# Score matmuls and transposes of probabilities in two runs in place of alternating, in a cross-attention layer in fp32

## The chip, the core and the metric

The kernel runs on one core of a Trainium2 chip. A core has TensorE (matrix products and transposes, with a queue of weight loads beside its matmuls), VectorE, ScalarE, GpSimd and SyncE (which issues DMAs here). The metric is the time of one execution on the device in microseconds (us); lower is better. Several runs are compared by their median.

## The reference

One layer of cross-attention in fp32. There are 32 sequences of 512 rows and, for each, a context of 77 rows, all 512 wide; 16 heads of 64 columns each.

```python
xs = layernorm(state, ln_gamma, ln_beta)          # 32 x 512 x 512
xc = layernorm(context, ln_gamma, ln_beta)        # 32 x  77 x 512
q = split_heads(xs @ Wq + bq)                     # 16 heads of 64
k = split_heads(xc @ Wk + bk)
v = split_heads(xc @ Wv + bv)
scores = jnp.einsum('bhqd,bhkd->bhqk', q, k) / 8
attn = jax.nn.softmax(scores, axis=-1)
o = jnp.einsum('bhqk,bhkd->bhqd', attn, v)        # heads side by side: 32 x 512 x 1024
out = o @ Wo + bo + state
```

## The kernel before

Every fp32 product is made of three passes: each operand is split into a rounded high part and a low remainder, and high x high, high x low and low x high are summed in the same PSUM bank (`three_passes`, lines 38 to 40). VectorE, ScalarE and GpSimd make the parts.

A first stage, some 260 us long, prepares the weights and projects the context of all sequences to keys and values, which go to DRAM. The second stage, `attend`, is the rest of the span. It loops over the 32 sequences (`batch`, one pass of a hardware loop, the first and last written out apart), and in each over eight steps p = 0 to 7. A step takes care of several pairs of heads at once, each in another phase; a pair fills the 128 rows of the array with two heads of 64:

- the queries of pair p are projected (`project_queries`, 12 matmuls of 512 columns);
- the pair of one step earlier (`one`) gets its scores: `score`, line 991, 12 matmuls S, four tiles of 128 query rows by three passes. An S loads 128 columns of `q_s` as weights and streams the 154 columns of `k_s` (two heads of 77 keys). Tiles 0 and 1 go to one bank (half 0), tiles 2 and 3 to another (half 1);
- the pair of two steps earlier (`two`) has its probabilities transposed: `transpose_prob`, line 1004, eight transposes T, two heads by four tiles. A T loads 77 columns of `prob` as weights and streams the 128 columns of the identity. Head 0 goes to bank 4, head 1 to bank 5;
- the pair of three steps earlier (`three`) is multiplied with its values (`weigh_values`, six matmuls of 512 columns).

In steps p = 3 to 6 four transposes of the next sequence's x follow (line 953). In step p = 2 the output projection of the sequence before follows the scores: four tiles of 24 matmuls (`output_tile`), which take turns in two banks, so that tile 2 waits until VectorE has added the residual to tile 0 and so emptied its bank (`add_residual`, line 802, `o_out`).

The other engines answer step by step. VectorE takes the maxima of each half as soon as its scores are there (`maxima`, line 776), ScalarE the exponentials (`exponentials`, line 896, eight of them), VectorE the reciprocals, GpSimd the division (line 694). Of the transposed probabilities ScalarE writes the high part (`probs_high`, line 907) and VectorE the low one (`probs_low`, line 788).

The order on every engine is the order in which the code is written out; semaphores tie the engines together. TensorE's waits around the change are these: the first S of a step waits for `q_lo` (its queries) and `exp_ready` (its bank is read), the seventh for `exp_ready` of the other bank; the first T waits for `probs_ready` (the division is done) and `pT_lo` (its bank is read), the fifth for `pT_lo` of the other bank. The first and the last pass aside, S and T come out of `scores_and_transposes` alone. In the drain at the end of the kernel, `scores` and `transpose_probs` are called apart.

Of the kernel before, what the change touches and what calls it, by code (L numbers as in the profile page):

```python
# [559 lines left out]
def attend(nc, sem, sb, banks, g):  # L560
    B, S, D, KEYS = g["B"], g["S"], g["D"], g["KEYS"]
    DH, PAIRS, DC, QT, W2 = g["DH"], g["PAIRS"], g["DC"], g["QT"], g["W2"]
# [12 lines left out]
    with ExitStack() as st:  # L575
# [366 lines left out]
        def _(pe):  # L942
# [34 lines left out]
            def score(b, p, n, first):  # L977

                j = PAIRS * b + p
                t, way = n // 3, n % 3  # L980
                h = t // 2
                if n == 0:
                    pe.wait_ge(q_lo, j + 1)
                    if p == 0:
                        pe.wait_ge(kb_split, 4 * b + 2)
                    if p == KEYS_EARLY:
                        pe.wait_ge(kb_split, 4 * b + 4)
                if n % 6 == 0 and not (first and p == 0):
                    pe.wait_ge(exp_ready, 2 * j + h - 1)
                q_part, k_part = ((0, 0), (0, 1), (1, 0))[way]  # L990
                mm = nc.tensor.matmul(ps_s[h][:, (t % 2) * W2:(t % 2 + 1) * W2], q_s[:, p % 2, q_part, t * P:(t + 1) * P],  # L991
                                      k_s[:, k_part, p, :], start=way == 0, stop=way == 2)
                if n % 6 == 5:
                    mm.then_inc(scores_ready, 1)

            def transpose_prob(b, p, n, first):

                j = PAIRS * b + p
                a, t = n // QT, n % QT
                if n == 0:  # L1000
                    pe.wait_ge(probs_ready, 2 * j + 2)
                if t == 0 and not (first and p == 0):
                    pe.wait_ge(pT_lo, 2 * j + a - 1)
                mm = nc.tensor.transpose(ps_pT[a][0:KEYS, t * P:(t + 1) * P], prob[:, p % 2, t, a, :], ident[:, :])  # L1004
                if t == QT - 1:
                    mm.then_inc(probs_transposed, 1)

            def scores(b, p, first):
                for n in range(3 * QT):
                    score(b, p, n, first)  # L1010

            def transpose_probs(b, p, first):
                for n in range(2 * QT):
                    transpose_prob(b, p, n, first)

            def scores_and_transposes(b, p, b2, p2, first):


                ahead = QT
                for n in range(3 * QT):  # L1020
                    score(b, p, n, first)
                    if n >= ahead:
                        transpose_prob(b2, p2, n - ahead, first)

            def weigh_values(b, p, first):
                j = PAIRS * b + p
# [31 lines left out]
            def batch(b, first, last):  # L1058
                for p in range(PAIRS):

                    one, two, three = (None if first and p < lag else (b - (p < lag), (p - lag) % PAIRS) for lag in (1, 2, 3))
                    if p < 7 and not (first and p == 0):
                        project_queries(b, p, first)
                    if p == 2 and not first:
                        weigh_values(*three, first)
                    if two:
                        scores_and_transposes(*one, *two, first)
                    elif one:
                        scores(*one, first)
                    if 3 <= p < 3 + DC and not last:  # L1070
                        transpose_x(b + 1, p - 3, first)
                    if p == 6:
                        project_queries(b, 7, first)
                    if p != 2 and three:
                        weigh_values(*three, first)
                    if p == 2 and not first:
                        for t in range(QT):
                            output_tile(b - 1, t, range(PAIRS), False)
# [47 lines left out]
```

## Time and profile before

| | |
|---|---|
| median of 3 runs | 2648.66 us (2644.74 to 2648.7) |
| profiled execution, span from the first to the last instruction | 2645.4 us |
| TensorE matmul, busy | 2595.3 us (98%) |
| TensorE weight load, busy | 2181.8 us (82%) |
| VectorE, busy | 1695.9 us (64%) |
| ScalarE, busy | 1274.4 us (48%) |
| GpSimd, busy | 805.8 us (30%) |
| mean granted TensorE clock | 0.997 of full speed |

The page of the profile names one execution. PE is TensorE's matmul queue, PEld its weight loads, DVE is VectorE, ACT ScalarE, POOL GpSimd. Matmuls are pipelined: the ends of their rows are modelled and overlap the next rows, so the distance from one start to the next tells the pace, not the duration. Idle time in brackets is that of the engine before the instruction, with the one that ended it.

### The profile page before, as it was taken

What the parts mean: (1) busy time and instruction counts of PE and PEld (TensorE: products, weight loads), DVE (VectorE), ACT (ScalarE), POOL (GpSimd) and SP (SyncE); (2) the same over time, 40 slices, a digit from 0 to 9 for tenths busy, and PEclk for the clock granted to TensorE, in tenths of its full rate; (3) what the DMA queues carried; (4) which work ended last, traced back from release to release, by engine and by line L of the source; (5) the groups of instructions that cost most, each with busy time, mean ns of one, the idle gap of its engine ahead of it and who ended that gap; (6) DMA issues with size and microseconds to landing.
All of it is one profiled execution on the core that took longest, in us unless ns stands there. A gap on an engine that the chain in (4) does not pass through costs nothing.

```text
span 2645.4 us, 45678 instructions
## 1 busy us (share of the span) xinstructions
PE 2595.3 (98%) x14352; PEld 2181.8 (82%) x14352; DVE 1695.9 (64%) x3368; ACT 1274.4 (48%) x5247; POOL 805.8 (30%) x824
## 2 busy tenths in 40 slices
PE   7999899999999999999999999999999999999999
PEld 5887788888888888888888888888888888888887
DVE  6323766666766666666676666666676666666654
ACT  3221544444555444444555544444455544444454
POOL 2000332333332333233332333233333233333332
PEclk9999999999999999999999999999999999999999
DMA  6332211111111111111111111111111111111101
GB/s 223 119 124 88 67 49 50 57 57 50 45 41 51 57 57 41 57 57 57 37 49 44 57 57 43 55 57 57 44 46 44 52 57 57 41 57 57 57 13 37
DMA packets 103546, 156.61 MB, mean 59 GB/s; under 512 B 38848, under 2 KB 38848, under 8 KB 103520
## 3 DMA queue, kind: packets, MB, share of 16 engines
q1 hardware_dynamic: 94880, 135.30, 15.9%
q10 hardware_dynamic: 8640, 20.98, 2.0%
q8 instruction: 15, 0.25, 0.0%
q14 instruction: 11, 0.09, 0.0%
HBM read 101.72 MB, written 54.53 MB: 59 GB/s over the span
## 4 chain that ended last, share of the span: by engine, by line
PE 74%; DVE 11%; issue 3%; ACT 2%; DVEq 0%; POOL 0%; ACTq 0%; POOLq 0%
PE bank L38 19%; PE bank L40 18%; PE bank L39 18%; PE bank L991 10%; PE bank L1004 8%; DVE x_stats L128 3%; DVE k_s L759 3%; PE bank L953 2%; ACT prob L896 1%; DVE q_s L769 1%; DVE k_s L763 1%; DVE pT_s L788 1%; DVE o_s L793 1%; DVE o_out L802 1%; ACT pT_s L907 1%
## 5 line engine op out<-in xcount | busy, mean ns | idle before, releaser
L694 POOL TENSOR_TENSOR prob<-prob,recip 128x308 f32<-128x308 f32 x512 | 358.1, 702 | 1444.3 <-DVE recip L783 1439.2
L896 ACT ACTIVATE prob<-bank,neg_max 128x77 f32<-128x77 f32 x2048 | 633.7, 334 | 170.0 <-DVE neg_max L776 170.0
L884 ACT ACTIVATE q_s<-bank,bq_c 128x512 fp32r<-128x512 f32 x256 | 176.0, 688 | 960.8 <-PE bank L40 935.5
L991 PEld LDWEIGHTS bank<-k_s,q_s 128*128 128x128 f32 x3072 | 513.2, 191 | 27.1 <-DVE q_s L769 4.4
L991 PE MATMUL bank<-k_s,q_s 128*128 128x154 f32 x3072 | 506.1, 298 | 3.8 <-DVE q_s L769 3.6
L896 ACT ACTIVATION_READ_ACCUMULATOR prob<-bank,neg_max 128x1 f32 x2048 | 438.1, 214 | 0.0
L38 PE MATMUL bank<-wo_s,o_s 128*128 128x512 f32 x1024 | 410.6, 401 | 16.9 <-DVE o_out L802 16.9
L776 DVE TENSOR_REDUCE neg_max<-bank 128x4 f32<-128x308 f32 x512 | 243.9, 477 | 273.2 <-PE bank L991 271.6
L38 PE MATMUL bank<-x_s,wq_s 128*128 128x512 f32 x1024 | 411.9, 402 | 3.1 <-POOL x_s L167 2.7
L39 PE MATMUL bank<-x_s,wq_s 128*128 128x512 f32 x1024 | 406.2, 397 | 0.0
L40 PE MATMUL bank<-x_s,wq_s 128*128 128x512 f32 x1024 | 406.0, 397 | 0.0
L39 PE MATMUL bank<-wo_s,o_s 128*128 128x512 f32 x1024 | 404.5, 395 | 0.0
L40 PE MATMUL bank<-wo_s,o_s 128*128 128x512 f32 x1024 | 404.3, 395 | 0.0
L1004 PE MATMUL bank<-ident,prob 128*77 128x128 f32 x2048 | 399.8, 274 | 3.7 <-DVE pT_s L788 3.7
L788 DVE TENSOR_TENSOR pT_s<-bank,pT_s 77x512 fp32r<-77x512 f32 x512 | 327.9, 680 | 65.5 <-ACT pT_s L907 65.5
L1004 PEld LDWEIGHTS bank<-ident,prob 128*77 128x77 f32 x2048 | 304.4, 149 | 4.1 <-issue 3.9
L907 ACT ACTIVATE pT_s<-bank 77x512 fp32r<-77x512 f32 x512 | 278.9, 608 | 2.4 <-PE bank L1004 2.4
L38 PEld LDWEIGHTS bank<-wo_s,o_s 128*128 128x128 f32 x1024 | 192.2, 188 | 74.0 <-DVE o_out L802 29.9
L38 PEld LDWEIGHTS bank<-x_s,wq_s 128*128 128x128 f32 x1024 | 193.3, 189 | 57.8 <-POOL x_s L167 10.6
L40 PEld LDWEIGHTS bank<-wo_s,o_s 128*128 128x128 f32 x1024 | 192.1, 188 | 46.9
L39 PEld LDWEIGHTS bank<-x_s,wq_s 128*128 128x128 f32 x1024 | 194.3, 190 | 43.9
L40 PEld LDWEIGHTS bank<-x_s,wq_s 128*128 128x128 f32 x1024 | 192.8, 188 | 45.6
(89 smaller groups left out, 3724.2 us busy)
## 6 DMA issues: line engine op xcount, KB each, us to landing
x_in<-in_x SPq DMA_DIRECT2D x32, 1024.0 KB, 5.4
x_bo<-in_x SPq DMA_DIRECT2D x32, 1024.0 KB, 5.7
out<-o_out SPq DMA_DIRECT2D x128, 256.0 KB, 2.0
v_scratch<-v_st ACTq DMA_DIRECT2D x20, 512.0 KB, 3.6
k_scratch<-k_st ACTq DMA_DIRECT2D x40, 256.0 KB, 2.0
k_in<-k_scratch SPq DMA_DIRECT2D x32, 308.0 KB, 3.1
v_in<-v_scratch SPq DMA_DIRECT2D x32, 308.0 KB
c_n<-in_ctx SPq DMA_DIRECT2D x20, 256.0 KB, 3.1
```

What stands on the lines that cost most here:

```text
L38: nc.tensor.matmul(out, s_hi, m_hi, start=first, stop=False)
L39: nc.tensor.matmul(out, s_hi, m_lo, start=False, stop=False)
L40: return nc.tensor.matmul(out, s_lo, m_hi, start=False, stop=last)
L128: nc.vector.bn_stats(g["x_stats"][:, t, :], g["x_in"][:, t, :]).then_inc(g["x_stats_done"], 1)
L694: pool.tensor_tensor(pr, pr, rc[:, :, None].to_broadcast([P, 4, KEYS]), ALU.mult).then_inc(probs_ready, 1)
L776: nc.vector.tensor_reduce(neg_max[:, p % 2, 2 * h:2 * h + 2, :].rearrange("p t a -> p (t a)"), ps_s[h][:, 0:2 * W2].rearrange("p (t k) -> ...
L788: nc.vector.tensor_tensor(pT_s[:, p % 2, a, 1, :], ps_pT[a][0:KEYS, :], pT_s[:, p % 2, a, 0, :].bitcast(F32), ALU.subtract).then_inc(pT_lo, 1)
L884: nc.scalar.activation(q_s[:, p % 2, 0, :], ps_proj[Q_BANK[p]][:, :], ACT.Identity, bias=bq_c[:, p:p + 1]).then_inc(q_hi, 1)
L896: last = nc.scalar.activation(prob[:, p % 2, t, a, :], ps_s[h][:, n * KEYS:(n + 1) * KEYS], ACT.Exp, bias=neg_max[:, p % 2, t, a:a + 1], a ...
L907: nc.scalar.activation(pT_s[:, p % 2, a, 0, :], ps_pT[a][0:KEYS, :], ACT.Copy).then_inc(pT_hi, 1)
L991: mm = nc.tensor.matmul(ps_s[h][:, (t % 2) * W2:(t % 2 + 1) * W2], q_s[:, p % 2, q_part, t * P:(t + 1) * P], k_s[:, k_part, p, :], start=w ...
L1004: mm = nc.tensor.transpose(ps_pT[a][0:KEYS, t * P:(t + 1) * P], prob[:, p % 2, t, a, :], ident[:, :])
```

## The change

In each step that has both, the last seven score matmuls no longer take turns with the transposes: all 12 S are issued, then all eight T. The two functions that are called are those of the drain and are not changed.

```diff
             def scores_and_transposes(b, p, b2, p2, first):
 
 
-                ahead = QT
-                for n in range(3 * QT):
-                    score(b, p, n, first)
-                    if n >= ahead:
-                        transpose_prob(b2, p2, n - ahead, first)
+                scores(b, p, first)
+                transpose_probs(b2, p2, first)
```

On TensorE in the loop over sequences, step p = 2, just ahead of the output projection, the queue before reads as follows (`bank2` and `bank3` hold scores, `bank4` and `bank5` transposed probabilities; in brackets the semaphores that a row waits for):

```order
L991 MATMUL bank2<-k_s,q_s 128x154 [waits exp_ready]
L991 MATMUL bank2<-k_s,q_s 128x154 x4
...
L1004 MATMUL bank4<-ident,prob 77x128 [waits pT_lo,probs_ready]
L991 MATMUL bank2<-k_s,q_s 128x154
L1004 MATMUL bank4<-ident,prob 77x128
L991 MATMUL bank3<-k_s,q_s 128x154 [waits exp_ready]
...
L1004 MATMUL bank5<-ident,prob 77x128 [waits pT_lo]
...
L38 MATMUL bank1<-wo_s,o_s 128x512 [waits o_lo]
```

Five S stand ahead of the first T; from there on T and S alternate, and a T is last. The same place in the changed kernel:

```order
L991 MATMUL bank2<-k_s,q_s 128x154 [waits exp_ready]
L991 MATMUL bank2<-k_s,q_s 128x154 x5
L991 MATMUL bank3<-k_s,q_s 128x154 [waits exp_ready]
L991 MATMUL bank3<-k_s,q_s 128x154 x5
...
L1004 MATMUL bank4<-ident,prob 77x128 [waits pT_lo,probs_ready]
L1004 MATMUL bank4<-ident,prob 77x128 x3
L1004 MATMUL bank5<-ident,prob 77x128 [waits pT_lo]
L1004 MATMUL bank5<-ident,prob 77x128 x3
...
L38 MATMUL bank1<-wo_s,o_s 128x512 [waits o_lo]
```

Seven S have moved ahead of the first T, the sixth S (the last one into `bank2`) no longer has a T in front of it, and the wait of the seventh S now stands ahead of the waits of the T. The rows behind are the same, and the other engines' queues are unchanged.

## Rows read from the trace of the kernel before

**Rows 1.** Page, busy us (share of the span) and instructions by engine.
```profile
PE 2595.3 (98%) x14352; PEld 2181.8 (82%) x14352; DVE 1695.9 (64%) x3368; ACT 1274.4 (48%) x5247; POOL 805.8 (30%) x824
```
**Rows 2.** Waits of TensorE, whole span: line waited for, us, times, longest.
```profile
PE bank L38 <- DVE o_out L802: 16.9, 30, 0.6
...
PE bank L1004 <- DVE pT_s L788: 3.7, 1, 3.7
...
PE bank L991 <- ACT prob L896: 0.3, 1, 0.3
```
**Rows 3.** Groups of the page, line 1004: count, busy us, mean ns, idle before.
```profile
L1004 PE MATMUL bank<-ident,prob 128*77 128x128 f32 x2048 | 399.8, 274 | 3.7 <-DVE pT_s L788 3.7
```
**Rows 4.** Timeline of weight loads, one step from 1202.87: start, us, instruction.
```profile
1202.87 0.75 PEld L991 LDWEIGHTS bank<-k_s,q_s 128*128 128x128 f32 x5
1203.54 0.15 PEld L1004 LDWEIGHTS bank<-ident,prob 128*77 128x77 f32 x1
1203.62 0.19 PEld L991 LDWEIGHTS bank<-k_s,q_s 128*128 128x128 f32 x1
1203.72 0.15 PEld L1004 LDWEIGHTS bank<-ident,prob 128*77 128x77 f32 x1
...
1204.84 0.15 PEld L1004 LDWEIGHTS bank<-ident,prob 128*77 128x77 f32 x1
1204.91 0.19 PEld L38 LDWEIGHTS bank<-pT_s,v_s 77*128 77x128 f32 x1
```
**Rows 5.** Timeline of weight loads in the drain: six S in a run.
```profile
2609.66 0.74 PEld L991 LDWEIGHTS bank<-k_s,q_s 128*128 128x128 f32 x6 [0.37 <-DVE q_s L769]
```
**Rows 6.** Timelines of loads and matmuls in the drain: eight T in a run.
```profile
2616.28 1.03 PEld L1004 LDWEIGHTS bank<-ident,prob 128*77 128x77 f32 x8
2617.27 0.19 PEld L38 LDWEIGHTS bank<-wo_s,o_s 128*128 128x128 f32 x1
...
2616.51 1.04 PE L1004 MATMUL bank<-ident,prob 128*77 128x128 f32 x8
```
**Rows 7.** Windows of TensorE: stretch, us, busy (instructions), granted clock, DMA share, GB/s.
```profile
2612.60:2615.80 3.20, 3.20 (x9) 0.50 0.01 3
300.00:2600.00 2300.00, 2283.14 (x12940) 1.00 0.16 50
2616.40:2617.30 0.90, 0.90 (x10) 1.00 0.00 0
```
**Rows 8.** Timeline of TensorE between output tiles 1 and 2, step p = 2.
```profile
1235.62 0.40 PE L39 MATMUL bank<-wo_s,o_s 128*128 128x512 f32 x1
1235.86 0.39 PE L40 MATMUL bank<-wo_s,o_s 128*128 128x512 f32 x1
1236.81 0.50 PE L38 MATMUL bank<-wo_s,o_s 128*128 128x512 f32 x1 [0.56 <-DVE o_out L802]
1237.15 0.39 PE L39 MATMUL bank<-wo_s,o_s 128*128 128x512 f32 x1
```
**Rows 9.** Timelines of VectorE and ScalarE in the same step.
```profile
1223.88 0.48 DVE L776 TENSOR_REDUCE neg_max<-bank 128x4 f32<-128x308 f32 x1 [2.05 <-PE bank L991]
...
1225.53 0.47 DVE L776 TENSOR_REDUCE neg_max<-bank 128x4 f32<-128x308 f32 x1
...
1236.10 0.66 DVE L802 TENSOR_TENSOR o_out<-bank,x_bo 128x512 f32<-128x512 f32 x1
...
1226.04 0.33 ACT L896 ACTIVATE prob<-bank,neg_max 128x77 f32<-128x77 f32 x1 [0.31 <-DVE neg_max L776]
```
**Rows 10.** Timeline of TensorE in the stretch of half clock, drain.
```profile
2613.20 0.63 PE L38 MATMUL bank<-pT_s,v_s 77*128 77x512 f32 x1
2613.63 0.63 PE L39 MATMUL bank<-pT_s,v_s 77*128 77x512 f32 x1
```

## The prediction

> **What bounds the kernel now.** I read the shares of the engines first. TensorE's matmuls cover 98% of the span, against 64% for VectorE and 48% for ScalarE [rows 1]. A busy share of TensorE alone proves little, since its ends are modelled, so the second view is what TensorE waits for. Only one entry repeats: 30 waits of 0.56 us (16.9 us together) for an `o_out` of VectorE [rows 2]. The wait of a score for ScalarE's exponentials occurs once, 0.3 us; that of a transpose for VectorE's `pT_s` once, 3.7 us. So almost everywhere the end is set by the pace at which TensorE gets through its own queue, and the question is what a score S and a transpose T cost in that queue, next to each other and among their own kind.
>
> The third view answers that: the weight loads of one step in order of time. A matmul needs its load ahead of it, and the next load starts when the matmul before it has begun, so distances between starts of loads are the pace, not the durations. In the alternating part the pattern is regular [rows 4]: from the load of a T to the next load 0.07 us, from the load of an S to the next 0.11 us. A pair costs 1.30 / 7 = 0.186 us (1203.54 to 1204.84, seven pairs). My reading: an S has a long load (128 columns) and a short matmul, a T a short load (77 columns) and a long matmul, so beside each other the long load runs beside the long matmul and the short one beside the short one.
>
> The kernel before also shows each kind alone, in the drain at its end:
> - six S in a run: their loads take 0.74 us, a single one 0.19, so (0.74 - 0.19) / 5 = 0.11 us from one to the next [rows 5]. No loss against the 0.11 in the mix: the load sets that pace.
> - eight T in a run: matmuls (1.04 - 0.27) / 7 = 0.11 us apart; the loads from the second one on follow at the same pace, for the load after the run stands at 2617.27, 0.76 us and seven distances behind the first matmul at 2616.51 [rows 6]. So a T among its kind costs 0.109 us, not 0.07: its short load has only its own long matmul to run beside, and the matmul sets the pace.
>
> **The change part by part.** Nothing is added or removed: 12 S and 8 T in a step before and after, and VectorE, ScalarE, GpSimd and SyncE keep their order. T was issued 2048 times [rows 3], 256 runs of eight, of which two are the drain's. So 254 steps are changed.
>
> *One step on TensorE.* Before, from the first S load to the load behind the last T: 1204.91 - 1202.87 = 2.04 us [rows 4]: 0.67 to the first T, 1.30 for seven pairs, 0.07 for the last T. After: 0.67 for the same first five S; seven further S by 0.11 = 0.77 to 0.78; the first T follows an S as it does today, so 0.07 for it; seven T by 0.109 = 0.76. Sum 2.28 us. The step grows by 0.24 us (0.23 to 0.25 with the rounding of the rows), and what grows is seven T by 0.036. What follows the run is not changed, since today too a T stands last.
>
> *What the first T costs* is not shown: no row has a T behind a run of S. From below it is 0.07, as behind a single S; from above 0.11, as inside a run. I take 0.07, the nearer row, for the neighbour ahead is an S in both. The other end adds 0.04 us a step.
>
> *The step ahead of the output projection* (p = 2) is different. There TensorE works off output tiles 0 and 1 and then stands until VectorE has added tile 0 (`o_out`): 1235.86 to 1236.81 to 1237.15 is 1.29 us where two matmuls take 0.47, so 0.82 us are lost [rows 8]. That happens 30 times. Its end is set by a chain of VectorE and ScalarE: the first maxima wait 2.05 us for the score matmul, the second follow on VectorE's own queue, ScalarE waits 0.31 us for these, and from there the queue runs through to `o_out` at 1236.10 [rows 9]. The chain hangs on the sixth S. That S has one T less ahead of it now and comes 0.07 us earlier. TensorE arrives at the wait 0.24 later, the chain ends 0.07 earlier, and 0.82 is more than the sum of both. So in these 30 steps the cost is absorbed and 0.07 us gained. If the cover were gone, they would cost 0.24 us each like the others.
>
> *Waits.* The first T's wait (probabilities divided, `pT_s` of the pair before) had seven S queued behind it and now has none; the seventh S's wait for the exponentials now stands ahead of all eight T. Both found their semaphore up but for the single entries of rows 2, and both waiters reach it later relative to what they wait for, or as early as 0.07 us before with steps over 6 us long, so I cost them at nothing. T's readers on ScalarE get the last T 0.24 us later, but stand behind eight exponentials of the next pair in ScalarE's queue, whose second half begins only at 1226.04 [rows 9], so they don't notice. In the first pass the 3.7 us wait can now be filled with seven S: at most 0.8 us gained once, ignored.
>
> *Sum.* 254 - 30 = 224 steps, less the one of the first pass with its wait = 223, by 0.24 = 53.5 us; 30 by -0.07 = -2.1 us. Together +51.4 us. On the span of 2645.4 that makes 2696.8. The page gives the profiled execution by its span; the median of the runs is 2648.66, 3.3 above. 2648.7 + 51.4 = **2700 us**, 1.9% slower.
>
> *A rule against the reading.* By my reading a load runs beside the matmul of the load ahead of it, in either order of kinds [rows 4, 6]. The Trainium skill (TensorE: Matmul & The Clock Gate, "The mechanism") says that a weight load overlaps with a running matmul only where their row groups differ. All 128 rows are in use here, so by that rule load and matmul would add up, in any order, and the sum would be zero. The distances 0.07 against 0.109 for the same T speak against it here.
>
> **Rivals.**
> 1. *Order does not matter (no change).* If a T in a run kept 0.07, the step would stay at 2.04 us and only the 30 earlier chains would remain: 2648.7 - 2 = 2647 us. For it: T stands alone only in the drain, where the neighbours are output matmuls. Against it: seven distances of 0.109 in that row [rows 6], under full clock (PEclk 1.00 from 2616.40 to 2617.30 [rows 7]).
> 2. *Faster.* The twelfth S comes 0.51 us earlier relative to the first (seven T by 0.073 no longer ahead of it). If the second maxima, and with them the chain to `o_out`, waited for it, the 30 stalls would shrink by 0.51 us each, 15 us: 2633 us, provided that T in a run costs 0.07. It decides only below 0.07 + 15 / (223 x 7) = 0.08 us for such a T. Against it: the second maxima follow the queue ahead of them without a gap [rows 9], and 0.109.
> 3. *Much slower through the clock.* The stretch from 2612.60 to 2615.80 was granted 0.50, the 1.2 GHz level [rows 7], and a matmul of 512 columns took 0.43 us there instead of 0.23 [rows 10]; TensorE had waited several times just before (0.37 us ahead of the scores in rows 5). One such stretch of eight matmuls costs 1.6 us. If the run of T let the clock fall once a batch, 32 of them cost 51 us more: 2751 us. Against it: the run of T in the drain has full clock, and from 300 to 2600 the mean is 1.00, though steps p = 3 to 6 already put four transposes of x behind the last T [rows 7]. The Trainium skill (TensorE: Matmul & The Clock Gate, "Part 4: PE-mode transpose") says that transposes don't count as activity for the clock in the way of matmuls. By that rule this rival gains; the windows of rows 7 don't bear it out, as the row of the lone run stands at 1.00.
>
> **How the numbers follow.** Forecast 2700 with 0.88; rival 1 0.05; rival 2 0.03; rival 3 0.03; the rest 0.01 is slower by less. The forecast's own range: below, 0.23 a step, and 0.03 less if the last T of a run gives something back: 223 x 0.20 - 2 = 43, 2691. Above, first T at 0.11 (0.28 a step) and no absorption at p = 2: 253 x 0.28 = 71, 2719. Range 2690 to 2720. Faster or slower means by over 0.2% (5.3 us), about what a measurement can tell from no change: faster 0.03, same 0.05, slower 0.92.
>
> **What would show it.** In the profile after: loads in a step at 0.11 throughout the S run, the second T's load 0.07 behind the first (0.11 would be the upper end), then 0.11; first S load to the load behind the last T 2.28 us; the 30 waits for `o_out` down from 0.56 us to about 0.25; no new repeated wait on TensorE; granted clock unchanged. T loads 0.07 apart in the run, waits for `o_out` that grow, or a granted clock below 1.00 in mid-span would make the forecast wrong.

## The result: 2.2% slower

The changed kernel takes 2704.99 us (median of 4 runs, 2704.34 to 2705.74), the kernel before, run beside it, 2647.3. The ratio is 1.0218, 95% interval 1.0204 to 1.0233. The forecast was 2700 with a range from 2690 to 2720. Time and direction came as forecast; one of its steps did not, and it shows below.

The profiled execution has a span of 2703.9 us, 58.5 more than before. The engines' shares in the page of the changed kernel (before: [rows 1]):

```profile
PE 2664.7 (99%) x14352; PEld 2250.8 (83%) x14352; DVE 1740.6 (64%) x3368; ACT 1270.9 (47%) x5247; POOL 754.7 (28%) x824
```

VectorE is 45 us busier and GpSimd 51 us less, though neither has another instruction or another order. That was not forecast.

**One step.** Weight loads of the changed kernel in a step p = 3 (start, us, instruction; rows of the same kind merged), to be read against [rows 4]:

```profile
1502.12 1.53 PEld L991 LDWEIGHTS bank<-k_s,q_s 128*128 128x128 f32 x12
1503.57 0.88 PEld L1004 LDWEIGHTS bank<-ident,prob 128*77 128x77 f32 x8
1504.41 0.47 PEld L953 LDWEIGHTS bank<-ident,x_n 128*128 128x128 f32 x4
```

From the first S load to the load behind the last T it takes 1504.41 - 1502.12 = 2.29 us, where it took 2.04. The eight T take 1504.41 - 1503.57 = 0.84 us, which is 0.07 for the first and seven times 0.11.

**The wait ahead of output tile 2** (matmuls, step p = 2), to be read against [rows 8]:

```profile
1487.63 0.39 PE L40 MATMUL bank<-wo_s,o_s 128*128 128x512 f32 x1
1488.25 0.50 PE L38 MATMUL bank<-wo_s,o_s 128*128 128x512 f32 x1 [0.23 <-DVE o_out L802]
1488.58 0.39 PE L39 MATMUL bank<-wo_s,o_s 128*128 128x512 f32 x1
```

0.95 us from the first to the third of these starts in place of 1.29. In the waits of TensorE's matmuls the 30 entries of [rows 2] have gone from 16.9 to 6.9 us:

```profile
PE bank L38 <- DVE o_out L802: 6.9, 30, 0.2
```

**Where the pass grew.** The distance from the first S load of a step to that of the next, mean over the 30 passes of the loop (us):

| step p | 0 | 1 | 2 | 3 | 4 | 5 | 6 | 7 | pass |
|---|---|---|---|---|---|---|---|---|---|
| before | 6.12 | 7.50 | 27.93 | 6.54 | 6.52 | 6.55 | 6.56 | 6.25 | 73.97 |
| after | 6.74 | 7.78 | 27.87 | 6.79 | 6.77 | 6.81 | 6.79 | 6.36 | 75.91 |
| difference | +0.62 | +0.27 | -0.05 | +0.25 | +0.25 | +0.25 | +0.23 | +0.11 | +1.94 |

30 x 1.94 = 58 us. Six steps are as forecast; against the 0.24 of the forecast p = 0 has 0.38 too much and p = 7 has 0.13 too little. A column of the table runs to the first S of the next step, so that of p = 7 holds the first projection of the next sequence. Loads of step p = 0 after the change:

```profile
1535.63 1.53 PEld L991 LDWEIGHTS bank<-k_s,q_s 128*128 128x128 f32 x12
1537.34 0.43 PEld L1004 LDWEIGHTS bank<-ident,prob 128*77 128x77 f32 x4 [0.17 <-DVE pT_s L788]
1537.93 0.43 PEld L1004 LDWEIGHTS bank<-ident,prob 128*77 128x77 f32 x4 [0.17 <-DVE pT_s L788]
1538.33 0.19 PEld L38 LDWEIGHTS bank<-pT_s,v_s 77*128 77x128 f32 x1
```

The first and the fifth T wait for `pT_s` of the pair before. The first stands 0.36 us behind the last S in place of 0.11, the fifth 0.31 behind the fourth in place of 0.11. This wait repeats in every pass, and it doesn't stand in the list of the matmuls' waits, where the modelled ends hide it; it stands in the list of the loads' waits of the changed kernel:

```profile
PEld bank L1004 <- DVE pT_s L788: 9.7, 58, 0.2
```

and the same list of the kernel before has an entry that is gone after the change:

```profile
PEld bank L38 <- POOL x_s L167: 10.6, 32, 0.4
```

In the stretch of p = 7 that projection used to wait for GpSimd's subtraction for `x_s` (a load of its matmuls 0.52 us behind the one ahead of it in place of 0.23; the load behind it followed after 0.11, so some 0.16 us were lost). TensorE now gets there later, and the wait is gone: a second place that absorbs the longer step.

The new wait of p = 0 begins at the end of step p = 6. VectorE casts four chunks of x (line 160), and GpSimd subtracts the first two of them (line 167). Timelines of VectorE and GpSimd before:

```profile
1498.10 1.42 DVE L160 CAST x_s<-x_in 128x512 fp32r<-128x512 f32 x4
...
1498.59 4.38 POOL L167 TENSOR_TENSOR x_s<-x_in,x_s 128x512 fp32r<-128x512 f32 x2 [1.21 <-DVE x_s L160]
```

and after:

```profile
1528.32 3.60 DVE L160 CAST x_s<-x_in 128x512 fp32r<-128x512 f32 x4
...
1528.82 2.82 POOL L167 TENSOR_TENSOR x_s<-x_in,x_s 128x512 fp32r<-128x512 f32 x2 [0.96 <-DVE x_s L160]
```

The first subtraction alone, before and after:

```profile
1498.59 2.67 POOL L167 TENSOR_TENSOR x_s<-x_in,x_s 128x512 fp32r<-128x512 f32 x1 [1.21 <-DVE x_s L160]
...
1528.82 1.40 POOL L167 TENSOR_TENSOR x_s<-x_in,x_s 128x512 fp32r<-128x512 f32 x1 [0.96 <-DVE x_s L160]
```

Before, the casts took 1.42 us and the subtractions 4.38; after, the casts 3.60 and the subtractions 2.82. One of the two engines stands while the other works, and the change turned round which: before, the casts were the short ones in 31 of 32 sequences, after it in one of 32. The Trainium skill (SBUF — State Buffer, "Who interferes with whom") says that a cast of VectorE in its two-port mode and a GpSimd instruction need the same pair of ports, and that whichever issues first holds it for its whole length. The trace agrees that one of them stands: the third and fourth cast took 1.5 us each in place of 0.42, GpSimd's first subtraction 1.40 in place of 2.67. Which of them issued first the rows don't show, for in both kernels GpSimd's row starts 0.17 us ahead of that of the third cast. VectorE is 2.2 us late behind this, and with it the maxima, the exponentials, `probs_high` and `probs_low` of step p = 7, whose `pT_s` the T of p = 0 wait for.

### The profile page after: what moved, and what is told of

The parts are those of the page before. It is cut to its first block, busy times and chain, and to the rows that moved or that the text cites. A ratio compares the mean times of both kernels' runs of the same rounds, so it can differ in the third digit from the quotient of the medians.

```text
span 2703.9 us, 45678 instructions
## 1 busy us (share of the span) xinstructions
PE 2664.7 (99%) x14352; PEld 2250.8 (83%) x14352; DVE 1740.6 (64%) x3368; ACT 1270.9 (47%) x5247; POOL 754.7 (28%) x824
## 4 chain that ended last, share of the span: by engine, by line
PE 75%; DVE 10%; issue 3%; ACT 2%; DVEq 0%; POOL 0%; ACTq 0%; POOLq 0%
PE bank L38 18%; PE bank L39 18%; PE bank L40 18%; PE bank L991 11%; PE bank L1004 8%; DVE x_stats L128 3%; DVE k_s L759 3%; PE bank L953 2%; ACT prob L896 1%; DVE q_s L769 1%; DVE k_s L763 1%; DVE pT_s L788 1%; DVE o_s L793 1%; DVE o_out L802 1%; ACT pT_s L907 1%
## 5 line engine op out<-in xcount | busy, mean ns | idle before, releaser
L991 PEld LDWEIGHTS bank<-k_s,q_s 128*128 128x128 f32 x3072 | 383.4, 192 | 26.8 <-DVE q_s L769 4.0
L991 PE MATMUL bank<-k_s,q_s 128*128 128x154 f32 x3072 | 375.9, 272 | 3.8 <-DVE q_s L769 3.5
L1004 PE MATMUL bank<-ident,prob 128*77 128x128 f32 x2048 | 272.9, 275 | 3.2 <-DVE pT_s L788 2.7
L1004 PEld LDWEIGHTS bank<-ident,prob 128*77 128x77 f32 x2048 | 224.8, 148 | 13.1 <-DVE pT_s L788 9.7
```

## Theories

*Theory.* A T behind another T costs 0.036 us more than a T behind an S, because its short load then has a long matmul beside it; seven of these a step are most of the result, and the meeting of casts and subtractions is a separate effect of some 10 us. *Rivals:* the cost comes from S in a run or from T behind all S; S and T beside each other are faster as such, whatever each takes; the waits of p = 0 come from the new order itself.

## Experiments

**Half as many neighbours.** In the changed kernel:

```diff
-                scores(b, p, first)
-                transpose_probs(b2, p2, first)
+                for n in range(6):
+                    score(b, p, n, first)
+                for m in range(4):
+                    transpose_prob(b2, p2, 2 * m, first)
+                    transpose_prob(b2, p2, 2 * m + 1, first)
+                    if m < 3:
+                        score(b, p, 6 + 2 * m, first)
+                        score(b, p, 7 + 2 * m, first)
```

> Six S, then in turn two T and two S, two T last: four places where a T follows a T in place of seven. Theory (a T that follows a T costs 0.036 us more, since its matmul and not its load sets the pace): the step grows by 4 x 0.036 = 0.145 us over 2.04, 223 steps of that less 2 us give +30 us over 2647, 2677 us; up to 7 more if VectorE and GpSimd meet at the casts as in the changed kernel. Rival (the cost comes from the first T standing behind all S, or from S in a run): a step nearly as long as in the changed kernel, 2695 to 2705.

Measured: 2671.46 us, 1.009 of the kernel before (1.0073 to 1.0106). Loads of a step:

```profile
1485.91 0.87 PEld L991 LDWEIGHTS bank<-k_s,q_s 128*128 128x128 f32 x6
1486.69 0.22 PEld L1004 LDWEIGHTS bank<-ident,prob 128*77 128x77 f32 x2
1486.87 0.30 PEld L991 LDWEIGHTS bank<-k_s,q_s 128*128 128x128 f32 x2
1487.10 0.22 PEld L1004 LDWEIGHTS bank<-ident,prob 128*77 128x77 f32 x2
```

Two T take 1486.87 - 1486.69 = 0.18 us, 0.07 and 0.11, two S 0.23. The step is 1488.09 - 1485.91 = 2.18 us long by the load behind the last T, as expected. The total is 5 us under what was expected, since p = 7, with its wait absorbed, did not grow (6.26 us). The casts of this kernel take 0.42 us each, as in the kernel before. The rival falls: S in runs of six and two cost what they always do.

**Casts ahead of the subtractions.** In the changed kernel GpSimd waits for all four casts. (The line also serves VectorE's own subtractions, which stand behind the casts anyway; their first starts 0.13 us later, counted from the first cast, than in the kernel before.)

```diff
-        eng.wait_ge(g["x_rounded"], g["DC"] * b + c + 1)
+        eng.wait_ge(g["x_rounded"], g["DC"] * b + g["DC"])
```

> The changed kernel, with GpSimd's two subtractions for x_s held until all four casts of VectorE are done. Theory (in step p = 0 the first and the fifth T wait for pT_s because two casts stood 1.1 us each behind GpSimd's subtractions, which had not happened in the kernel before): casts back to 0.42 us, the first T of p = 0 0.11 us behind the last S in place of 0.36, the fifth 0.11 in place of 0.31; 0.45 us less in p = 0, at most 0.2 us back in p = 7 where a projection waits for the subtraction; 31 passes: 2695 us (2690 to 2699). Rival (the wait in p = 0 comes from the new order of S and T itself): no change, 2705.

Measured: 2695.03 us, 1.0182 (1.0165 to 1.0199). VectorE's casts, GpSimd's subtractions and the loads of p = 0:

```profile
1523.01 1.43 DVE L160 CAST x_s<-x_in 128x512 fp32r<-128x512 f32 x4
...
1524.52 3.50 POOL L167 TENSOR_TENSOR x_s<-x_in,x_s 128x512 fp32r<-128x512 f32 x2 [1.97 <-DVE x_s L160]
...
1530.33 1.53 PEld L991 LDWEIGHTS bank<-k_s,q_s 128*128 128x128 f32 x12
1531.78 0.88 PEld L1004 LDWEIGHTS bank<-ident,prob 128*77 128x77 f32 x8
```

The casts are back to 1.43 us, the waits in p = 0 are gone (the T follow in 0.88 us), and p = 0 takes 6.35 us in place of 6.74. The projection of p = 7 did not wait again, so that this absorption belongs to the longer step and not to the casts. 10 of the 58 us belong to the order of casts and subtractions, the rest to S and T.

**The same delay in the kernel before.** The third and fourth cast are held behind the subtractions:

```diff
         dve.wait_ge(g["xT_ready"], g["DC"] * b + c + 1)
+        if c >= 2:
+            dve.wait_ge(g["x_split_g"], g["DC"] // 2 * b + c - 1)
```

> The kernel before, with its third and fourth cast held behind GpSimd's first and second subtraction, so that VectorE is as late as in the changed kernel. Theory (the meeting of casts and subtractions is a matter of some ns, and the kernel before was on its good side): the first T of step p = 0 stands earlier in the queue here than in the changed kernel and so waits longer, some 1.3 us, less 0.16 that the projection in p = 7 no longer waits: 31 x 1.2 = +37 us, 2684 us (2665 to 2690). Rival (the late casts are hidden by the 6 us of a step): 2647.

Measured: 2694.01 us, 1.0179 (1.0162 to 1.0196), 4 us over the upper end of what was expected. Loads in p = 0:

```profile
1529.01 0.63 PEld L993 LDWEIGHTS bank<-k_s,q_s 128*128 128x128 f32 x5 [0.40 <-ACT prob L898]
1531.05 0.14 PEld L1006 LDWEIGHTS bank<-ident,prob 128*77 128x77 f32 x1 [1.41 <-DVE pT_s L790]
```

The first T stands 1.6 us behind the last S ahead of it, and the first S waits as well, 0.40 us for the exponentials, which had not been counted. So alternating depends on VectorE being on time more than two runs do: the first T stands behind five S, not 12. A delay of this kind cost the changed kernel 10 us and costs the kernel before 45.

**A shorter T.** In the changed kernel six of eight T stream 64 columns:

```diff
+                w = P if t == 0 else 64
-                mm = nc.tensor.transpose(ps_pT[a][0:KEYS, t * P:(t + 1) * P], prob[:, p % 2, t, a, :], ident[:, :])
+                mm = nc.tensor.transpose(ps_pT[a][0:KEYS, t * P:t * P + w], prob[0:w, p % 2, t, a, :], ident[0:w, 0:w])
```

> The changed kernel, with six of the eight T of a step streaming 64 columns of 64 rows in place of 128 of 128 (half of these tiles is left out); loads still of 77 columns. Theory (the streaming of T sets the pace of the run): only the two T that follow a full one cost 0.036 more, the step is 2.11 us in place of 2.29, 223 steps and 2 us less: 2661 us, up to 7 more with the late casts: 2658 to 2670. Rival (a T behind a T costs 0.036 more whatever it streams, by its load, its bank or its semaphores): 2700 to 2705.

Measured: 2776.29 us, 1.0487 (1.0469 to 1.0504), outside both. Loads of three short T, and the full one ahead of them:

```profile
1542.70 0.15 PEld L1005 LDWEIGHTS bank<-ident,prob 128*77 128x77 f32 x1
1542.97 0.28 PEld L1005 LDWEIGHTS bank<-ident,prob 64*77 64x77 f32 x3
```

Three short loads take 0.28 us, a single one 0.14 to 0.15, so they follow each other every 0.07 us: with half the columns a T behind a T goes at the pace of its load, as the theory has it. But the first short load stands 0.27 us behind the full one, and the loads of 128 rows behind short ones wait 0.21 us. This change of rows, four times a step, is about as much as the total is over the theory; as a comparison of totals the experiment failed, and its short T differ from the full ones in their rows as well as in their columns.

**Scores beside the projection.** The kernel before, the first four S behind Q 8 to 11, matmuls 8 to 11 of the query projection (and in a second kernel all 12 S behind the 12 Q, with T in a run):

```diff
+                        between(3 * c + i)          # behind each matmul of the projection
...
+                        if 7 <= n < 7 + mixed:      # second kernel: 0 <= n < 12
+                            score(*one, n - 7, first)
```

> The kernel before, with the first four S of a step set between the last matmuls of the query projection Q (one S after each of Q 8 to 11), the other eight S alternating with T as before; not in step p = 7, which has no projection ahead. Theory (a step's pace is the longer of loads and streaming, neighbour by neighbour): in a row these S pay their loads, 0.111 us each; between Q, whose streaming of 512 columns takes 0.233, the load is covered and only the 154 columns are left, 0.07 us by the ratio of columns. 4 x 0.04 = 0.16 us a step in seven of eight steps, in p = 2 absorbed by the wait for o_out: 186 x 0.16 = -30 us, 2618 us (2610 to 2630). Rival (pace depends on S and T alone, or an S between Q costs a full load as well): 2647 or slower.

> As the last one, with all 12 S between the 12 Q, and the eight T in a run behind. Theory: 12 S by 0.07 and eight T by 0.109 are 1.71 us in place of 1.93: 0.2 us a step, 186 steps, 2610 us, if no wait comes in: the scores now end with the projection, and ScalarE's queue has the query ahead of the exponentials, so T may wait for pT_s; that would show as a first T far behind the load ahead of it and could eat up the gain. Rival: as above, T in a run then makes it 2700.

Measured: 2645.63 us, 0.9995 (0.9985 to 1.0004), no change, and 2731.43 us, 1.0318 (1.0301 to 1.0335). Both missed. Loads with four S between Q:

```profile
1443.30 0.19 PEld L995 LDWEIGHTS bank<-k_s,q_s 128*128 128x128 f32 x1
1443.53 0.19 PEld L975 LDWEIGHTS bank<-x_s,wq_s 128*128 128x128 f32 x1
1443.64 0.19 PEld L995 LDWEIGHTS bank<-k_s,q_s 128*128 128x128 f32 x1
1443.88 0.19 PEld L975 LDWEIGHTS bank<-x_s,wq_s 128*128 128x128 f32 x1
```

The distances are 0.23 to 0.24 and 0.11 by turns, in sum what a Q and an S take each among its own. The mistake was to look for the load of S alone. It is covered by Q's long matmul, but Q's own load of 128 columns then stands beside the short matmul of S and takes 0.11. So the rule that fits S, T and Q is: *from one load to the next it takes the longer of this load and of the matmul ahead of it.* An S gains only where the load behind it is short, and of these three that is T. In the kernel before, all eight T already stand behind an S. In the second kernel the run of T costs what it costs in the changed kernel, and waits of S (line 995) for ScalarE and of Q (line 975) for VectorE come on top:

```profile
PEld bank L995 <- ACT prob L896: 23.1, 31, 0.8
PEld bank L975 <- DVE q_s L769: 16.5, 32, 0.9
```

**A longer load.** Every T loads 128 columns, in both orders:

```diff
+                at = min((2 * t + a) * KEYS, 2 * QT * KEYS - P)
-                mm = nc.tensor.transpose(ps_pT[a][0:KEYS, t * P:(t + 1) * P], prob[:, p % 2, t, a, :], ident[:, :])
+                mm = nc.tensor.transpose(ps_pT[a][:, t * P:(t + 1) * P],
+                                         prob[:, p % 2].rearrange("p t a k -> p (t a k)")[:, at:at + P], ident[:, :])
```

> The kernel before, S and T alternating, but every T loads 128 columns of prob in place of 77 (the 51 further columns give rows that nobody reads; the last tile of each pair is taken from shifted columns, so that part is not computed). Rule drawn from the pairs between Q: from one load to the next it takes the longer of this load (0.11 for 128 columns, 0.07 for 77) and of the matmul ahead of it (S 0.07 at most, T 0.11, Q 0.23), so that alternating gains only because T's short load meets S's short matmul. With a long load nothing is gained: every distance is 0.11, the step 0.225 + 19 x 0.11 = 2.31 us, 0.27 over 2.04; 223 steps: 2708 us (2700 to 2716), no better than two runs. Rival (S and T beside each other are faster as such, by their banks, by their kinds): 2647.

> The changed kernel with the same 128-column loads of T (same part not computed). Rule: 0.04 more a step than the changed kernel (the first T's load, 0.11 in place of 0.07), 2.32 us, as long as the alternating one: 2705 to 2720 us, within 10 us of it, the rest being whether casts and subtractions meet. Rival: 2705, 58 over the alternating one.

Measured: 2663.86 us alternating, 1.007 (1.0053 to 1.0087), and 2707.62 in two runs, 1.0234 (1.0217 to 1.0251). The first missed both of its figures. The second is within its range, but the two are 44 us apart where within 10 was expected. Alternating loads:

```profile
1482.48 0.14 PEld L1005 LDWEIGHTS bank<-ident,prob 128*128 128x128 f32 x1
1482.53 0.20 PEld L991 LDWEIGHTS bank<-k_s,q_s 128*128 128x128 f32 x1
1482.67 0.14 PEld L1005 LDWEIGHTS bank<-ident,prob 128*128 128x128 f32 x1
1482.72 0.20 PEld L991 LDWEIGHTS bank<-k_s,q_s 128*128 128x128 f32 x1
```

Behind the load of 128 columns the next one starts after 0.05 us, sooner than behind 77 columns, and from the load of S to that of T it takes 0.14 to 0.15 in place of 0.11. A pair is 0.20 us in place of 0.186, still under the 0.22 of an S and a T apart. So this pair of kernels did not test what it was meant for. The rule as it stands gives neither distance: 0.05 is less than the 0.07 of an S matmul (an estimate from Q's 512 columns in 0.233), 0.14 more than S's load and T's matmul. It is not that S is slower behind this T: 0.137 us also lie between the last of several S in a run and the first such T, and the matmuls of S and T start 0.155 us apart as in the kernel before, those of T and S 0.041 in place of 0.030. The row of this load begins later, and why stays open.

**A longer S.** S of six pairs in eight stream 256 columns, in both orders:

```diff
+                w = W2 if p in (1, 7) else 256
+                keys = k_s[:, k_part].rearrange("q m c -> q (m c)")[:, p * W2:p * W2 + w]
-                mm = nc.tensor.matmul(ps_s[h][:, (t % 2) * W2:(t % 2 + 1) * W2], q_s[:, p % 2, q_part, t * P:(t + 1) * P],
-                                      k_s[:, k_part, p, :], start=way == 0, stop=way == 2)
+                mm = nc.tensor.matmul(ps_s[h][:, (t % 2) * W2:(t % 2) * W2 + w], q_s[:, p % 2, q_part, t * P:(t + 1) * P],
+                                      keys, start=way == 0, stop=way == 2)
```

> The kernel before, S and T alternating, with S of six pairs in eight (not pairs 1 and 7) streaming 256 columns of k_s in place of 154; what is computed stays, the further columns are overwritten or not read. Theory (alternating gains where a load of T, 0.07, stands behind a matmul of S that is no longer than it): 256 columns take 0.116 us by the ratio to Q's 512 in 0.233, so a T behind an S costs 0.116 in place of 0.073; eight of these and four or five S by 0.005 give 0.37 us a step, about 190 steps: 2717 us (2700 to 2725). Rival (S and T beside each other are faster as such): the difference to two runs stays near 58 us, whatever each of them takes.

> The changed kernel with the same wider S. Theory: 12 S by 0.116 in place of 0.111, 0.06 us a step: 2716 us (2705 to 2725); of the 58 us between the two orders only the steps of pairs 1 and 7 are left, 0.25 us a step in one of them and absorbed in the other, and the casts of p = 6: within 20 us of the alternating one. Rival: 58 us over the alternating one.

Measured: 2712.2 us alternating, 1.0243 (1.0226 to 1.026), and 2726.3 in two runs, 1.0298 (1.0281 to 1.0316). The first within its range, the second 1 us above; 14 us between the two orders in place of 58. Loads alternating:

```profile
1520.56 0.14 PEld L1006 LDWEIGHTS bank<-ident,prob 128*77 128x77 f32 x1
1520.68 0.19 PEld L993 LDWEIGHTS bank<-k_s,q_s 128*128 128x128 f32 x1
1520.79 0.15 PEld L1006 LDWEIGHTS bank<-ident,prob 128*77 128x77 f32 x1
```

and in two runs:

```profile
1525.54 1.61 PEld L993 LDWEIGHTS bank<-k_s,q_s 128*128 128x128 f32 x12
1527.07 0.93 PEld L1006 LDWEIGHTS bank<-ident,prob 128*77 128x77 f32 x8
1527.96 0.25 PEld L953 LDWEIGHTS bank<-ident,x_n 128*128 128x128 f32 x2
```

Behind a T load the next now follows after 0.12 us in the mix, in place of 0.07: the load didn't change, the matmul ahead of it did. A pair is 0.23 us either way, and both orders need 2.42 us for a step (1522.28 - 1519.86, by the row of the transposes of x that follows, and 1527.96 - 1525.54). Steps p = 3 to 7 of the two kernels agree within 0.05 us, p = 1 within 0.01. What is left is p = 0 with its S of 154 columns (6.67 against 6.12 us), where the run also waits for `pT_s` as the changed kernel does. This is the experiment that decides: with the S matmul about as long as the T matmul, order no longer matters in these steps; the rival, that S and T beside each other are faster as such, falls.

**A version that beats both.** By the pair of the wider loads, 0.20 us in place of 0.22 apart, X, the transposes of x with their loads of 128 columns, should gain too if they stand behind S. In the kernel before, X of steps p = 3 to 6 is set behind the first four S:

```diff
                     score(b, p, n, first)
+                    if n < ahead and beside:
+                        transpose_x(*beside, first, [n])
```

> The kernel before, with the four transposes of x (X) of steps p = 3 to 6 set one behind each of the first four S, in place of in a run behind the last T; first and last pass as before. Theory (a short matmul S gains where a short load stands behind it): in the run of transposes with 128-column loads beside S, a pair took 0.197 us in place of 0.111 + 0.109; four pairs by 0.023 are 0.09 us a step, four steps, 30 passes: -11 us, 2636 us (2630 to 2645), if no wait comes in and the casts of p = 6 don't meet GpSimd's subtractions. Rival (the gain is bound to T's own short load of 77 columns): 2647 or slower.

Measured: 2647.19 us, 1.0001 (0.9992 to 1.001), no change. Steps p = 3 to 5 gained 0.09 to 0.13 us each, but p = 6 lost 0.18 and p = 7 lost 0.15. Waits of the loads:

```profile
PEld bank L38 <- POOL x_s L167: 14.9, 32, 0.5
...
PEld bank L38 <- DVE q_s L769: 6.7, 31, 0.3
```

With X gone from the place behind T in p = 6, the projection of pair 7 arrives before VectorE has read its bank (6.7 us, an entry that the kernel before has only once with 0.3 us), and the one of p = 7 waits longer for GpSimd (14.9 us in place of 10.6). So the last kernel leaves p = 6 as it was:

```diff
-                        beside = (b + 1, p - 3) if 3 <= p < 3 + DC and not last and not first else None
+                        beside = (b + 1, p - 3) if 3 <= p < 2 + DC and not last and not first else None
```

> As the last one, with X beside S in steps p = 3 to 5 alone; in p = 6 X stays in a run behind the last T. Theory (the gain of X beside S was 0.10 us a step in p = 3 to 5, and was given back in p = 6 and 7, where the projection that followed then waited 0.25 us longer for the queries of the pair before and 0.14 us longer for GpSimd's subtraction): without the step that brings TensorE too early, 30 passes x 0.31 = -9 us, 2638 us (2634 to 2643). Rival (VectorE and GpSimd set the length of the pass there, and any gain ahead of p = 6 is given back in p = 6 and 7): 2647.

Measured: 2635.01 us (2634.0 to 2636.5), 0.9956 of the kernel before (0.9943 to 0.997). Loads in p = 3:

```profile
1466.58 0.19 PEld L994 LDWEIGHTS bank<-k_s,q_s 128*128 128x128 f32 x1
1466.72 0.14 PEld L955 LDWEIGHTS bank<-ident,x_n 128*128 128x128 f32 x1
1466.77 0.20 PEld L994 LDWEIGHTS bank<-k_s,q_s 128*128 128x128 f32 x1
1466.92 0.14 PEld L955 LDWEIGHTS bank<-ident,x_n 128*128 128x128 f32 x1
```

A pair of S and X takes 0.19 to 0.20 us, where they took 0.22 apart. So putting more transposes behind S makes the kernel 0.4% faster than the kernel before, and it needs a place where nobody waits. The steps account for 9 us of it (30 passes by 0.30); the other 3 lie outside the loop and were not followed.

## Why the forecast came out as it did

- *The step, 0.24 us longer:* 0.25 measured, in p = 1 and 3 to 6 (0.23 to 0.27). The reading of loads and matmuls side by side held; the pairs with longer S showed its cause.
- *The first T at 0.07:* the nearer bound was right. The T load behind a run of S is followed after 0.07 us, as behind a single S.
- *p = 2 absorbed:* -0.07 forecast, -0.05 measured; the wait for `o_out` fell from 0.56 to 0.23 us, about the 0.25 that was named.
- *Waits at nothing:* this step failed. "both waiters reach it later relative to what they wait for" assumed that the other engines keep their times. VectorE did not: the casts of p = 6 lost their turn to GpSimd, the T of p = 0 stand 0.45 us later in the loop's passes (0.25 at the first, 0.20 at the fifth), and the sign "no new repeated wait on TensorE" did not come. Held apart, this costs 10 us (2705 to 2695).
- *A place that was missed:* the wait of p = 7, 10.6 us in all, stands in the list of the loads' waits, and the prediction works from that of the matmuls alone. It absorbed 0.13 us of p = 7 in every pass, as the wait in p = 2 did there.
- *Sum:* +51.4 forecast, +57.7 measured (2704.99 - 2647.3). The two misses account for the difference: p = 0 0.38 us a pass too much, 31 x 0.38 = +12, p = 7 0.13 too little, 31 x 0.13 = -4, so 51 + 12 - 4 = 59. That they have opposite signs is luck.
- *Rivals:* T in a run did not keep 0.07 (1). The chain to `o_out` did not shorten beyond 0.07 (2). The mean granted clock is 0.997 before and after (3).
- *The rule of the Trainium skill weighed there* (TensorE: Matmul & The Clock Gate, "The mechanism") would have made load and matmul add up in any order. The same section of the Trainium skill also lets a load for the background weight buffer go ahead of running matmuls, which the prediction left out. Alternating S and T at 0.186 us a pair against 0.22 apart does not agree with adding up, and with S of 256 columns the difference goes away, as it does when loads and matmuls run side by side.

## What to carry to other kernels

Where TensorE is the bound and matmuls are short, read the starts of the weight loads and try each distance as the longer of this load and of the matmul ahead of it (that held here for S, T and Q, not for transposes with loads of 128 columns); then put the instructions with short loads behind those with short matmuls. Read the waits of the loads beside those of the matmuls, whose modelled ends hide stalls of some tenths of a us. When a change moves one engine by tenths of a us, look for places where VectorE casts beside GpSimd: which of them goes first can turn round, and with it who is late.

## What was not expected of the hardware

- Which of cast and subtraction stands turned round without any change to either. In the 12 kernels whose casts and subtractions wait for what they always did, GpSimd's first subtraction started 491 to 495 ns behind the first cast where GpSimd then stood, and 494 to 508 ns, once 492, where the casts stood. The two overlap, so this distance alone does not decide. In the changed kernel the first cast took 427 ns in place of 412 to 414, and ScalarE's copy of the queries (line 884) started 0.08 us behind it in place of 0.24 ahead of it. The three other kernels in which the casts stood (shorter T, longer loads in two runs, longer S in two runs) show the same 0.08; in all the others, the first sequence apart, the copy starts ahead. Whether that is the reason is not settled.
- Where GpSimd stood, it stood behind VectorE's own first subtraction too: its first subtraction ended 1.12 to 1.15 us behind the end of that one in the kernel before, and 1.12 to 1.15 us behind the end of the second cast in the changed kernel.
- From a T load of 77 columns to the next load it takes 0.07 us here, from an S load of 128 columns 0.11. The Trainium skill (TensorE: Matmul & The Clock Gate, "LDWEIGHTS (loading the stationary operand)") puts the time of a load at the number of columns over 1.2 GHz, by estimate 64 and 107 ns for 77 and 128 columns. T and S agree with it within 0.01 us. S and the T of 128 columns do not quite: by that figure two such loads would need 0.213 us, one behind the other, and they take 0.197 a pair; here the measurement decides.
- In a run of transposes a load of 64 rows stood 0.27 us behind one of 128 rows, and one of 128 rows 0.21 us behind one of 64, in place of 0.07 to 0.11.
